# Three transforms a pair instead of five, with the second set of values turned by ScalarE

**Profile.** How to read it: one execution, slowest core, us unless ns; L and a number is a source line. 1 busy time by engine, 2 the same in 40 slices (tenths; PEclk the granted TensorE clock), 3 DMA queues, 4 the chain that set the end, 5 groups by cost and what they waited for, 6 DMA issues and landing times.

```text
span 224.8 us, 6753 instructions
## 1 busy us (share of the span) xinstructions
PE 215.2 (96%) x2779; PEld 148.4 (66%) x2779; DVE 138.3 (61%) x407; ACT 111.0 (49%) x208; POOL 137.7 (61%) x165
## 2 busy tenths in 40 slices
...
GB/s 152 335 434 425 388 140 50 4 3 47 47 4 51 0 50 0 50 3 23 28 25 26 23 73 3 23 143 70 4 26 93 26 0 3 25 73 50 0 3 47
DMA packets 19918, 16.69 MB, mean 74 GB/s; under 512 B 15920, under 2 KB 16304, under 8 KB 19504
## 3 DMA queue, kind: packets, MB, share of 16 engines
...
## 4 chain that ended last, share of the span: by engine, by line
PE 86%; DVE 6%; DMA 2%; issue 2%; POOL 1%; ACT 1%; SPq 0%; DVEq 0%; ACTq 0%
PE psum L802 44%; PE psum L967 20%; PE psum L785 10%; PE psum L918 4%; PE psum L903 2%; DMA ctx_sb<-ctx 2%; DVE probs L696 1%; DVE raw_stats L640 1%; PE psum L793 1%; PE psum L885 1%; PE psum L866 1%; ACT xn L537 1%; DVE x_sb L745 1%; PE psum L867 1%; PE psum L868 1%
## 5 line engine op out<-in xcount | busy, mean ns | idle before, releaser
L802 PE MATMUL psum<-xt_hi,wg 128*128 128x128 f16 (+1 forms) x504 | 54.0, 213 | 0.0
L802 PE MATMUL psum<-xt_hi,wu 128*128 128x128 f16 (+1 forms) x504 | 53.9, 213 | 0.0
L802 PE MATMUL psum<-xt_lo,wg 128*128 128x128 f16 (+1 forms) x504 | 53.9, 213 | 0.0
L802 PE MATMUL psum<-xt_lo,wu 128*128 128x128 f16 (+1 forms) x504 | 53.8, 213 | 0.0
L527 POOL TENSOR_TENSOR hid_lo<-hid,hid_hi 128x512 f16<-128x512 f32 (+2 forms) x32 | 33.0, 1037 | 29.0 <-ACT hid_hi L631 29.0
L802 PEld LDWEIGHTS psum<-xt_hi,wg 128*128 128x128 f16 x504 | 44.8, 98 | 6.2 <-issue 5.5
L802 PEld LDWEIGHTS psum<-xt_hi,wu 128*128 128x128 f16 x504 | 44.9, 98 | 3.0 <-issue 2.1
L802 PEld LDWEIGHTS psum<-xt_lo,wu 128*128 128x128 f16 x504 | 45.0, 98 | 0.8
L802 PEld LDWEIGHTS psum<-xt_lo,wg 128*128 128x128 f16 x504 | 45.1, 98 | 0.7
L967 PE MATMUL psum<-wd,hid_hi 128*128 128x512 f16 x112 | 42.5, 379 | 0.1
L967 PE MATMUL psum<-wd,hid_lo 128*128 128x512 f16 x112 | 42.4, 379 | 0.0
...
## 6 DMA issues: line engine op xcount, KB each, us to landing
...
```

The source lines that it names most:

```text
L802: last = nc.tensor.matmul(psum[:, bank, a * n:(a + 1) * n], w[:, k, m * P:(m + 1) * P], xt[:, e, k, tok], start=(k == 0 and part == 0), st ...
```

**Old kernel.**

| what | value |
|---|---|
| median of 3 runs | 225.85 us (225.62 to 226.16) |
| profiled execution, its own time | 226.68 us |
| span in the profile | 224.8 us |
| PE busy | 215.2 us (96%) |
| DVE, ACT, POOL busy | 138.3, 111.0, 137.7 us |
| chain that ended last | PE 86%, DVE 6%, DMA 2%, issue 2% |
| mean granted TensorE clock | 0.991 |

**Task.**

```python
qf = fft(layernorm(x), axis=time); kf = fft(ctx, axis=time)
corr = ifft(qf * conj(kf)).real
w, idx = top_k(corr over lags, 8); w = softmax(w)
att = sum_i w[i] * ctx[min(idx[i] + pos, 63)]        # per channel
x = x + tanh(g_xattn) * att
h = silu(layernorm(x) @ W_gate.T) * (layernorm(x) @ W_up.T)
x = x + tanh(g_ffn) * (h @ W_down.T)                 # hidden width 1792
```

**Modification.** The constant matrices are packed anew. For pairs 1 to 7 one transform of ctx, `kspec` with the "values" matrix, gives the even frequencies (64 rows) and the odd ones (64 rows) together; one `wspec` does the same for the weights; `qspec` gives the even ones twice. That is three transforms of three f16 products, nine passes, where there were five, fifteen passes. Real and imaginary parts lie in blocks of 32 partitions. The exchanged copy of the values that the mix needs comes from four ScalarE copies of 32 partitions x 1024 (`turn`), and the copies out of PSUM are now one of 128 x 1024 (`vcopy`) and two of 64 x 1024 (`kcopy`). Pair 1 does `kspec`, `qspec` and `lags` in f32, without `k_hi`, `k_lo`, `q_hi`, `q_lo`, `p_hi`, `p_lo`; its weights and mix stay split. `sub`, `exp` and `sum` become `sub`, `sub8`, `exp`, `exp8`, `total`, `mask`, each with its own semaphore. `prod` and `mixed` have one buffer instead of two. ORDER is another list, with the steps interleaved anew, and the warm-up matmuls are 12 and 8 instead of 12, 3 and 2. The table load of the f32 matrices gets a third part (320 columns).

```diff
-FORWARD = ("even_kv", "even", "odd_v", "odd")
+FORWARD32 = ("even_kv", "even", "odd_v", "odd")
+PACKED32 = ("values", "query")
+FORWARD = ("query", "values", "weights")
...
-WARM_UP = ((12, 4), (3, 7), (2, 7))
+WARM_UP = ((12, 4), (8, 7))
...
+def packed_matrices():
+    t = np.arange(L)
+    half = L // 2
+    f, g = np.arange(half), np.arange(half) + 0.5
...
+    nyquist = cos(np.array([half]))
+    even = np.hstack([cos(f), nyquist, -sin(f[1:])])
+    odd = np.hstack([cos(g), -sin(g)])
+    even_v, odd_v = even.copy(), odd.copy()
+    even_v[-1, 0] += L
+    odd_v[-1] -= odd_v.sum(0)
+    even_q = even.copy()
+    even_q[:, 0] = 0
...
+    query = np.hstack([even_q, np.roll(even_q, half, axis=1)])
+    forward = [query, np.hstack([even_v, odd_v]), np.hstack([even, odd])]
+    return forward, lags, mix_plain, mix_turned
...
+                if step == "vcopy" and p > 0:
                     act.wait_ge(k_spectra, p + 1)
...
+                    nc.scalar.activation(v_spec[:, e, :, :], psum[:, k_bank(p, 0):k_bank(p, 1) + 1, :], ACT.Copy,
+                                         scale=SPEC).then_inc(v_copied, 1)
+                if step == "kcopy" and p > 0:
...
+                    nc.scalar.activation(k_spec[rows(n), e, :, :], psum[0:L, k_bank(p, 0):k_bank(p, 1) + 1, :], ACT.Copy,
                                          scale=SPEC).then_inc(k_copied, 1)
...
+                if step == "turn":
+                    to, first = ((0, 32), (32, 0), (64, 96), (96, 64))[n]
+                    act.wait_ge(v_copied, copies(p))
+                    if p > 2:
+                        act.wait_ge(mixed_done, 4 * p - 4)
+                    nc.scalar.activation(v_turned[to:to + 32, e, :, :], v_spec[first:first + 32, e, :, :],
+                                         ACT.Copy).then_inc(v_turns, 1)
...
-                if step == "sum":
+                if step == "total":
+                    dve.wait_ge(exp8_done, nth("exp8", p, n))
...
+                if step == "mix_prod" and p > 0:
+                    m, b = n // 2, n % 2
+                    dve.wait_ge(w_spectra, nth("wspec", p))
+                    if m == 0:
+                        dve.wait_ge(v_copied, copies(p))
+                    else:
+                        dve.wait_ge(v_turns, 4 * p)
...
+                    nc.vector.scalar_tensor_tensor(mixed[:, n, :], psum[:, w_bank(p, m, b), :], MIX_UP,
+                                                   (v_spec, v_turned)[m][:, e, b, :], ALU.mult, ALU.mult)\
+                      .then_inc(mixed_done, 1)
...
+                    elif p == 1:
+                        pe.wait_ge(packed_loaded, 16)
+                        pe.wait_ge(ctx_loaded[1], 16)
+                        last = transform32(banks, "values", ctx_sb[:, p, :])
...
                 if step == "vspec":
...
-                    else:
-                        pe.wait_ge(k_copied, 2 * p + 2)
-                        last = transform(banks, "odd_v", k_hi[:, e, :], k_lo[:, e, :])
-                    last.then_inc(v_spectra, 1)
+                    pe.wait_ge(whole_loaded, 16)
+                    transform32([v_bank(p, b) for b in range(2)], "odd_v", ctx_sb[:, p, :]).then_inc(v_spectra, 1)
...
+                if step == "lags" and p == 1:
+                    pe.wait_ge(prod_done, 4)
+                    for c in range(CH):
+                        for b in range(2):
+                            last = nc.tensor.matmul(psum[:, lag_bank(p, b), (2 * c + b) * L:(2 * c + b + 1) * L],
+                                                    prod[:, b, c * P:(c + 1) * P],
+                                                    consts32[:, PACKED_LAG0:PACKED_LAG0 + L], start=True, stop=True)
...
-                    transform([w_bank(p, n, b) for b in range(2)], ("even", "odd")[n], w_hi[:, e, :], w_lo[:, e, :])\
+                    transform([w_bank(p, 0, b) for b in range(2)], "weights", w_hi[:, e, :], w_lo[:, e, :])\
                         .then_inc(w_spectra, 1)
```

More of the change, by code:

```diff
@@ L75, with cos, sin @@
 WHOLE_FIRST = 2 * P
-WHOLE_LAG0 = len(FORWARD) * P
+WHOLE_LAG0 = len(FORWARD32) * P
 WHOLE_MIX0 = WHOLE_LAG0 + L
-WHOLE_CONSTS = WHOLE_MIX0 + 2 * L
+PACKED0 = WHOLE_MIX0 + 2 * L
+PACKED_LAG0 = PACKED0 + len(PACKED32) * P
+WHOLE_CONSTS = PACKED_LAG0 + L
+def packed_matrices():
+    t = np.arange(L)
+    half = L // 2
+    f, g = np.arange(half), np.arange(half) + 0.5
+    def cos(n):
+        return np.cos(2 * np.pi * np.outer(t, n) / L)
+    def sin(n):
+        return np.sin(2 * np.pi * np.outer(t, n) / L)
+    nyquist = cos(np.array([half]))
[6 more added lines that the diff above has]
+    even_q[:, 0] = 0
+    none = np.zeros((1, L))
+    twice = 2 * np.ones((half, 1))
+    twice[0] = 1
+    plain = np.vstack([twice * cos(f).T, nyquist.T, 2 * cos(f[1:]).T])
+    turned = np.vstack([none, -2 * sin(f[1:]).T, none, 2 * sin(f[1:]).T])
+    lags = np.vstack([plain, turned]) / (L * SPEC)
+    mix_plain = np.vstack([plain, 2 * cos(g).T, 2 * cos(g).T])
+    mix_turned = np.vstack([none, -2 * sin(f[1:]).T, none, 2 * sin(f[1:]).T, -2 * sin(g).T, 2 * sin(g).T])
+    query = np.hstack([even_q, np.roll(even_q, half, axis=1)])
+    forward = [query, np.hstack([even_v, odd_v]), np.hstack([even, odd])]
+    return forward, lags, mix_plain, mix_turned
 def whole_table():
@@ L83, in whole_table @@
     forward = [np.vstack([m, m]) for m in (even_kv, even, odd_v, odd)]
-    return np.hstack(forward + [lags, mix_even, mix_odd]).astype(np.float32)
+    (query, values, *_), packed_lags, *_ = packed_matrices()
+    packed = [np.vstack([m, m]) for m in (values, query)] + [packed_lags]
+    return np.hstack(forward + [lags, mix_even, mix_odd] + packed).astype(np.float32)
 def constant_table():
-    even, even_kv, odd, odd_v, lags, mix_even, mix_odd = spectral_matrices()
+    forward, lags, mix_plain, mix_turned = packed_matrices()
     table = np.zeros((P, CONSTS), np.float16)
@@ L95, in parts @@
         return high, (m - high).astype(np.float16)
-    for n, m in enumerate((even_kv, even, odd_v, odd)):
+    for n, m in enumerate(forward):
         for part, v in enumerate(parts(m)):
@@ L102, in constant_table @@
         table[:, LAG0 + part * L:LAG0 + (part + 1) * L] = v
-    for n, m in enumerate((mix_even, mix_odd)):
+    for n, m in enumerate((mix_plain, mix_turned)):
         for part, v in enumerate(parts(m)):
@@ L112 @@
 ORDER = """
[L113 to L167, removed]
@@ L168 @@
-h_lo:7.3 down:7.1 down:7.2 down:7.3 out:7 store:7
+warm:0 stats1:0 rstd1:0 kspec:0 q_norm:0 vspec:0 kcopy:0 kcopy:0.1 qspec:0 stats1:1 vcopy:0 vcopy:0.1 rstd1:1
+prod:0 prod:0.1 lags:0 gates:0 q_norm:1 scales:0 kspec:1 max:0 sub8:0 match:0 lags:0.1 warm:0.1 exp8:0 kcopy:1
+sub:0 total:0 exp:0 max:0.1 kcopy:1.1 mask:0 sub8:0.1 vcopy:1 scale:0 stats1:2 wt:0 w_hi:0 qspec:1 match:0.1
+rstd1:2 turn:1 wspec:0 sub:0.1 prod:1 exp8:0.1 exp:0.1 wspec:0.1 prod:1.1 turn:1.1 mask:0.1 lags:1 total:0.1
+q_norm:2 mix_prod:0 k_hi:2 scale:0.1 mix_prod:0.2 q_hi:2 wt:0.1 max:1 q_lo:2 mix:0 w_hi:0.1 turn:1.2 sub:1
@@ new lines @@
+wspec:0.2 k_lo:2 match:1 exp:1 wspec:0.3 turn:1.3 mix:0.1 mix_prod:0.1 k_hi:3 sub8:1 k_lo:3 mix_prod:0.3
+kspec:2 exp8:1 residual:0 mix:0.2 kcopy:2 mix:0.3 vcopy:2 mask:1 rstd2:0 total:1 kcopy:2.1 residual:0.1
+scale:1 xn:0 xt:0 w_rows_hi:1 stats1:3 rstd2:0.1 qspec:2 x_hi:0 w_t:1 turn:2 x_lo:0 rstd1:3 prod:2 gate:0
+prod:2.1 p_hi:2 w_rows_lo:1 q_norm:3 up:0 p_hi:2.1 p_lo:2 w_t:1.1 tanh:0 stats1:4 turn:2.1 p_lo:2.1 gate:0.1
+silu:0 xn:0.1 stats1:5 rstd1:4 xt:0.1 hid:0 tanh:0.1 lags:2 x_hi:0.1 rstd1:5 silu:0.1 up:0.1 q_hi:3 x_lo:0.1
@@ new lines @@
+h_hi:0 max:2 q_lo:3 k_hi:4 wspec:1 sub:2 turn:2.2 h_lo:0 gate:0.2 mix_prod:1 exp:2 mix_prod:1.1 m_hi:1 sub8:2
+match:2 q_norm:4 m_lo:1 exp8:2 m_hi:1.1 tanh:0.2 mask:2 m_lo:1.1 kspec:3 total:2 up:0.2 mix_prod:1.2 kcopy:3
+scale:2 mix_prod:1.3 m_hi:1.2 silu:0.2 m_hi:1.3 m_lo:1.2 mix:1 hid:0.1 w_rows_hi:2 mix:1.1 stats1:6 h_hi:0.1
+gate:0.3 m_lo:1.3 w_t:2 hid:0.2 vcopy:3 w_rows_lo:2 mix:1.2 kcopy:3.1 residual:1 h_lo:0.1 h_hi:0.2 qspec:3
+w_t:2.1 q_norm:5 h_lo:0.2 up:0.3 prod:3 tanh:0.3 prod:3.1 rstd2:1 p_hi:3 down:0 silu:0.3 p_hi:3.1 hid:0.3
@@ new lines @@
+p_lo:3 xn:1 h_hi:0.3 wspec:2 p_lo:3.1 x_rows_hi:1 mix_prod:2 q_hi:4 x_t:1 h_lo:0.3 mix_prod:2.1 lags:3 k_hi:5
+down:0.1 turn:2.3 x_rows_lo:1 max:3 m_hi:2 k_lo:4 match:3 x_t:1.1 down:0.2 turn:3 m_lo:2 m_hi:2.1 down:0.3
+sub:3 sub8:3 m_lo:2.1 exp:3 mix_prod:2.2 exp8:3 kspec:4 mix_prod:2.3 m_hi:2.2 q_lo:4 gate:1 total:3 kcopy:4
+out:0 vcopy:4 mask:3 up:1 scale:3 m_hi:2.3 kcopy:4.1 m_lo:2.2 gate:1.1 tanh:1 m_lo:2.3 q_hi:5 silu:1 qspec:4
+k_lo:5 tanh:1.1 w_rows_hi:3 mix:2 prod:4 mix:2.1 w_t:3 prod:4.1 mix:2.2 p_hi:4 up:1.1 hid:1 p_hi:4.1 p_lo:4
@@ new lines @@
+silu:1.1 turn:3.1 p_lo:4.1 residual:2 gate:1.2 h_hi:1 turn:3.2 w_rows_lo:3 hid:1.1 turn:3.3 lags:4 rstd2:2
+w_t:3.1 up:1.2 max:4 tanh:1.2 h_lo:1 xn:2 sub:4 x_rows_hi:2 gate:1.3 q_lo:5 match:4 exp:4 x_t:2 up:1.3
```

(108 more changed lines are left out.)

126 lines of the change are left out of this document (65 added, 61 removed).

**Estimate beforehand.** The prediction took TensorE as the bound from the first feed-forward matmuls on: 225.85 - 10.2 (transforms) + 1 (f32) - 1 (waits saved) + 0.5 (new waits) = 216.1 us. It forecast 216 us, between 213 and 219.5.

**Effect.** The edit saved 3.3% of the run time.

The changed kernel takes 218.48 us (median of 4, 217.65 to 219.11) against 226.0 us before (median of 4): ratio 0.9665, 95% interval 0.9627 to 0.9703. That is 7.5 us less; 216.0 us had been forecast, with 213 to 219.5 as the range. Medians and ratios from here on leave out a run that took over 1.5% longer than the fastest of its kernel; such times are named apart.

What follows compares the result with a forecast made beforehand.

Steps and rivals of the forecast that it cites:

- Price of a transform: On TensorE's chain, six matmuls were put at 0.70 to 0.75 us; fourteen transforms gone save 9.8 to 10.5 us.
- ScalarE is not the bound: Turns and wider copies add 35 us to ScalarE, near 145 of 215 us; 1 us allowed for delaying TensorE.
- TensorE sets the end from the first feed-forward matmuls on: From those matmuls on, whatever work TensorE no longer has comes off the end: 9.8 to 10.5 us for fourteen transforms.
- Pair 1 in f32: Pair 1's f32 transforms and lags on TensorE give back an estimated 1 us at most over split ones.
- waits saved: In the head, pair 1 without low parts avoids waits such as one on POOL: 0 to 1 us better, 1 summed.

**Why the prediction was right, and which step was not.**

**The main cause is the matmuls that are gone.** The kernel before with only the fourteen transforms left out (two of five in each of seven pairs, and the waits that hung on them) took 218.26 us, against 226.07 us for the kernel before and 218.48 us for the whole change. The changed kernel with fourteen transforms done once more took 226.37 us, the time of before.

**Price of a transform: right.** The prediction took 0.70 to 0.75 us for six matmuls. PE busy fell by 10.9 us when fourteen were left out, and the tail from the first run of `down` matmuls on, where TensorE is busy for 20.00 us of each 20 up to 200 us, fell by 7.5 us for ten. Each of the six covers 64 partitions, and the two sequences' products start together. In the trace before, a transform reads (start, duration, what):

```profile
61.79 0.39 PE L785 MATMUL psum<-w_hi,consts 64*128 64x512 f16 x2
62.02 0.38 PE L785 MATMUL psum<-w_lo,consts 64*128 64x512 f16 x2
62.23 0.38 PE L785 MATMUL psum<-w_hi,consts 64*128 64x512 f16 x2
```

Two at a time start some 0.22 us apart, as single full-size ones of 512 columns do, which makes the 0.65 us of a transform behind another; one alone takes 0.75 us. The Trainium skill, page "TensorEngine Tiling (Array Packing)", section "Theoretical Speedup", allows up to 2x for a contraction of 64 or less; this trace agrees, with two products started in each 0.22 us.

**ScalarE is not the bound: right.** The prediction had it near 145 us of busy time and allowed 1 us of harm; it was 145.1 us. Without the 28 turning copies of 1054 ns each ScalarE was busy for 115.8 us, and the kernel took 219.05 us, no less than with them.

**The step that failed: that TensorE sets the end from the first feed-forward matmuls on, so that all fourteen count in full.** The first feed-forward matmuls start near 30 us, but up to the first run of `down` matmuls (59.3 us before, 57.0 us after) TensorE still waits for DVE, ScalarE and POOL in places: it is idle for 6.45 us of this head before and 6.9 us after. Four of the fourteen transforms lay in this head. With the fourteen left out of the kernel before, the head became 0.9 us shorter for 3.0 us of work less, and TensorE's idle time in it grew from 6.45 to 8.87 us; the ten in the tail counted in full. The measured 218.48 us still lies in the range of 213 to 219.5 us, toward its slow end: the range was wide enough for the miss, but the step did not hold. For work added to the changed kernel the share is less certain: five more transforms in its tail cost 3.4 us, and five at its head 1.8 us by the medians, 2.4 us at the lower mean clock, and 2.8 us in the one traced run.

**Two terms were mis-sized with it.** Pair 1 in f32 was put at 1 us of extra TensorE time, of which the prediction's own 2.00 against 1.50 us for two transforms already takes 0.5 us, and it named no measured time for split lags. It measures about 1.7 us: its lags take 1.84 us (18.51 to 20.35 us) against 0.71 us split (23.54 to 24.25 us before), and its two transforms 0.96 and 1.06 us against 0.75 us each. The Trainium skill, page "FP8 and Floating Point Precision", section "TensorE Precision Notes", counts four passes for true f32, against three products of the split. The transforms agree with it roughly (1.3 to 1.4 times the time), the lags with their 64 columns are 2.6 times as long, so there the measurement decides. And the waits, forecast to shrink by a net 0.5 us, grew: TensorE's idle time went up by 0.6 us, from 9.6 to 10.2 us. The prediction had put the whole of its 0 to 1 us for waits saved into the sum.

**The sum as measured:** -10.5 us (fourteen transforms) + 1.7 us (pair 1 in f32) + 0.6 us (idle) = -8.2 us, the difference of the spans, 224.8 and 216.6 us. The smaller items of the head, such as three more warm-up matmuls and the slow stretches below, aren't separated in it. The prediction's terms add up to -9.7 us, and by the medians it was -7.5 us; the traced spans differ by 0.7 us more than the medians.

**The rest of the change is neutral as a whole.** Against the kernel before with the fourteen transforms left out, the changed kernel has 2.1 us more PE busy time and 1.9 us less idle time. The parts are not neutral one by one: with pair 1 back in split f16, in the changed order, the kernel took 223.2 us. In a run of it that took 226.99 us TensorE waited 2.4 us for POOL and had a clock of 0.61 from 15 to 20 us and 0.50 to 0.58 from 25 to 35 us; how much of that the shorter runs share is open. The new order, the finer softmax steps, the wider copies and the single buffers were not tried alone.
